# Writing out the first and last turns of an eight-unit attention schedule, engine by engine

## The chip, the cores and the metric

The kernel runs on all eight cores of one Trainium2 chip. Each core takes one of eight sequences, and no data passes between cores. The metric is device time in microseconds of the slowest core, as the median of several executions. The profile shows one execution on its slowest core, core 5.

## The reference, cut to what matters

One transformer layer with adaptive layer norm: a gated linear attention with a delta rule, then a mixture of 16 experts of which four are chosen per token.

```python
h = _layernorm(x) * (1 + ca) + sa
qkv = h @ W_qkv.T;  z = h @ W_z.T                  # 16 key heads, 2 value heads each
beta = sigmoid(h @ W_b.T);  decay = exp(-softplus(h @ W_a.T + dt_bias) * exp(A_log))
q, k, v = split(causal_conv_of_4_taps(qkv));  k = k / max(norm(k), 1e-12)
def step(state, q_t, k_t, v_t, b_t, d_t):
    delta = (v_t - k_t @ state) * b_t
    state = state * d_t + outer(k_t, delta)
    return state, q_t @ state
x = x + ga * ((rmsnorm(o) * norm_w * silu(z)) @ W_out.T)
h = _layernorm(x) * (1 + cb) + sb
x = x + gb * (routed_experts(h) + shared_expert(h))
```

x is (8, 256, 256), so one core has 256 tokens of 256 features. 16 heads of 128 make qkv 8192 wide and z 4096 wide.

## The kernel before

The program is written with explicit engines and semaphores: each of the five engines gets its own list of instructions, and whoever needs a result waits on a semaphore. `adaln_layer` calls `attention_phase`, then `experts_phase`. Between the two all engines meet.

**Units and chunks.** The heads go in eight units of two heads (`UNITS`, 0 to 7). A head has two value heads, so most tiles are 128 x 512: four blocks of 128. The 256 tokens are two chunks of 128, numbered 0 and 1. Inside a chunk the recurrence is solved as a triangular system: for each unit the inverse of a 128 x 128 matrix is built by doubling, in `LEVELS` 2, 4, 8, 16, 32, 64, for chunk 0 and chunk 1 side by side.

**The steps of a unit.** TensorE's functions, with the lines on which their multiplications stand in the trace: `project` (L382, L383, L387) makes k, q, v0, v1, z0 and z1, each in two calls (b = 0, 1) of six multiplications, where weights and h are split into a high and a low part; `turn` (L401) transposes keys (Kt, Kback) and values; `spread_decay` (L413) copies the decays over all rows; `gram` (L425) multiplies keys with keys and queries; `start_inverse` (L432, through the helper `four`), `level` (L446) and `update` (L456, L459) build the inverse; `solve` (L477) and `residual` (L432) solve with two corrections, so that Y0, res1, Y1, res2, Y2 follow each other; `state` (L490) and `read_state` (L498) carry the state from chunk 0 to chunk 1; `outputs` (L432), `turn_outputs` (L512) and `project_outputs` (L523) make the result. `modulate` (L542) and `spread_gates` (L553) prepare what the end of the layer needs. `keep_busy` (L342) multiplies zeros into a bank that nobody reads: fillers. In the experts, L1438 is a filler of the same kind and L1445 the transpose of x.

ScalarE makes the high parts of weights (`split_high`, L689; `first_high_part`, L792), the last tap of the convolutions (`last_tap`, L695), key squares (L702), `key_back` (L708), `silu_z` (L726), and empties inverse and Y (L744, L752). VectorE does the other three taps (`convolve`, L982), `normalise_keys` (L995), the `scan` over the decays (L1003), `key_products` (L1022) and `query_products` (L1030), `first_level` (L1039), `level` (L1047), `take_residual` (L1054), `gate_outputs` (L1090), the gate arithmetic (`take_gates`, L1172 to L1179) and identity fills (`fill_identity`, L1121). GpSimd makes the low parts (`split_low`, L919), the identities added to the systems (L927) and the roots (L924, L941).

**Turns.** Each engine loops over `TURNS = range(UNITS + 6)`. A turn is one fixed list of steps; a step is written `at(i - 3, solve, 0, 1)`, which calls it for unit i - 3 if that unit exists. So one turn works on several units at different ages, and the first and last turns are the same list with steps missing. Some steps of unit 0 stand ahead of the loop, and some fillers and modulation steps are put in by conditions such as `if i == UNITS + 2`.

**Banks.** The results of TensorE go to eight banks of PSUM. Bank 0 collects the layer's sum; each of the other seven has a fixed cyclic order of users (`BANK_ORDER`), for example

```python
"A1": ["dec0", "q", "z0", "dec1", "gram1", "z1", "v1", "V1t"],
"P1": ["S", "QS", "PY0", "PY1", "Ot0", "Ot1"],
```

Two semaphores per bank count its uses: `filled` and `emptied`. `count(step, n)` gives the place of a use, `n * len(order) + i`; `wait_free` waits until all uses ahead of it are emptied. A use can't start before its predecessor in the bank is read. For unit 0, `FIRST_ROUND` changes A1's order to q, dec0, dec1, z0, gram1, and so on.

**Loads.** SyncE issues the loads: the weights of unit n wait until the projections of unit n - 2 are emptied, the output weights of unit n until the output projections of unit n - 2 are done (`projected[1]`), and expert weights go into the same tiles at the end, as does the last modulation block (`wmod_rest`), behind the outputs of unit 5.

Of the kernel before, what the change touches and what calls it, by code (L numbers as in the profile page):

```python
# [12 lines left out]
SEQS, T, P = 8, 256, 128  # L13
# [48 lines left out]
FIRST_ROUND = {"A1": ["q", "dec0", "dec1", "z0", "gram1", "z1", "v1", "V1t"]}  # L62
STEP = {s: (bank, i) for bank, steps in BANK_ORDER.items() for i, s in enumerate(steps)}

# [37 lines left out]
def attention_phase(nc, k, ins):  # L102
# [6 lines left out]
    with ExitStack() as ctx:  # L109
# [119 lines left out]
        def count(step, n):  # L229
            b, i = STEP[step]  # L230
            if n == 0 and b in FIRST_ROUND:
                i = FIRST_ROUND[b].index(step)
            return n * len(BANK_ORDER[b]) + i
# [45 lines left out]
        TURNS = range(UNITS + 6)  # L279
# [3 lines left out]
        def _(sp):  # L283
# [25 lines left out]
            for n in range(2, UNITS + 2):  # L309
# [28 lines left out]
        def _(pe):  # L338
            def keep_busy(times):

                for _ in range(times):
                    pe.matmul(bank("res1_0"), zeros[:], zeros[:].unsqueeze(1).broadcast_to([P, 4, P]),  # L342
                              start=True, stop=True)
# [226 lines left out]
            keep_busy(4)  # L570
            turn_decays()
            turn(0, "Kback")
            keep_busy(4)
            spread_decay(0, 0)
            spread_decay(0, 1)

            for i in TURNS:
                at(i - 3, read_state, "KS")
                at(i - 1, project, "q", 1) if i > 1 else None
                at(i - 2, level, 16, 0)  # L580
                at(i - 2, update, 8, 1)
                at(i - 1, turn, "Kt") if i > 1 else None
                at(i - 3, read_state, "QS")
                at(i - 2, level, 16, 1)
                if i < UNITS + 3:
                    at(i - 4, project_outputs, 0, 1)
                at(i - 3, solve, 0, 1)
                at(i - 2, update, 16, 0)
                at(i - 2, update, 16, 1)
                at(i - 4, project_outputs, 1, 0)  # L590
                at(i - 3, residual, 1, 1)
                at(i - 2, level, 32, 1)
                at(i - 1, project, "z0", 0)
                at(i - 1, project, "z0", 1)
                at(i - 1, turn, "Kback") if i > 1 else None
                at(i - 3, outputs, 0)
                at(i - 1, spread_decay, 1) if i > 1 else None
                at(i - 2, level, 32, 0)
                at(i - 3, solve, 1, 1)
                if i == UNITS + 2:  # L600
                    spread_gates(0, 0)
                at(i - 1, gram, 0)
                at(i - 2, update, 32, 1)
                at(i - 2, update, 32, 0)
                at(i - 3, residual, 2, 1)
                if i == UNITS + 2:
                    spread_gates(0, 1)
                at(i - 1, gram, 1)
                at(i - 2, level, 64, 1)
                at(i - 2, level, 64, 0)  # L610
                at(i - 1, project, "v0", 0)
                at(i - 1, project, "v0", 1)
                at(i - 3, solve, 2, 1)
                if i == UNITS + 2:
                    spread_gates(1, 0)
                at(i - 1, project, "z1", 0)
                at(i - 2, update, 64, 0)
                at(i - 2, update, 64, 1)
                at(i - 1, project, "z1", 1)
                at(i - 3, outputs, 1)  # L620
                if i == UNITS + 2:
                    spread_gates(1, 1)
                    keep_busy(1)
                at(i - 1, start_inverse, 1)
                at(i - 2, solve, 0, 0)
                at(i - 1, start_inverse, 0)
                at(i - 1, project, "v1", 0)
                at(i - 1, project, "v1", 1)
                at(i - 1, level, 2, 1)
                at(i - 1, level, 2, 0)  # L630
                if i == UNITS + 1:
                    modulate(0, 0)
                at(i - 2, residual, 1, 0)
                at(i - 1, turn, "V0t")
                at(i - 1, update, 2, 1)
                at(i - 4, project_outputs, 1, 1)
                at(i - 2, solve, 1, 0)
                at(i - 1, update, 2, 0)
                at(i, project, "k", 0) if i else None
                if i == UNITS + 1:  # L640
                    modulate(0, 1)
                at(i - 2, residual, 2, 0)
                at(i, project, "k", 1) if i else None
                at(i - 1, level, 4, 0)
                at(i - 3, turn_outputs, 0)
                at(i - 1, level, 4, 1)
                at(i - 1, turn, "V1t")
                if i == UNITS + 1:
                    modulate(1, 0)
                at(i - 2, solve, 2, 0)  # L650
                if i == UNITS + 1:
                    modulate(1, 1)
                at(i - 1, update, 4, 0)
                if i == UNITS + 2:
                    project_outputs(UNITS - 1, 0, 0)
                    project_outputs(UNITS - 1, 0, 1)
                    modulate(2, 1)
                    modulate(3, 0)
                    modulate(3, 1)
                    keep_busy(3)  # L660
                at(i - 3, turn_outputs, 1)
                at(i, spread_decay, 0) if i else None
                at(i - 1, update, 4, 1)
                if i < UNITS + 2:
                    at(i - 3, project_outputs, 0, 0)
                at(i - 1, level, 8, 0)
                at(i - 2, state)
                if i == UNITS + 1:
                    modulate(2, 0)
                at(i, project, "q", 0) if i else None  # L670
                at(i - 1, level, 8, 1)
                at(i - 1, update, 8, 0)
            keep_busy(8)

        @block.scalar
        def _(act):
# [146 lines left out]

            act.dma_start(k.x[:], ins["x"]).then_inc(x_in, 16)
# [25 lines left out]
            for i in TURNS:  # L850
                at(i - 4, split_high, "v0")
# [964 lines left out]
```

## Time and profile before

| what | us |
|---|---|
| median of three executions (396.93 to 398.32) | 397.83 |
| the profiled execution | 398.27 |
| its span on core 5 | 396.5 |
| spans of the eight cores | 393.5 to 396.5 |
| TensorE busy | 358.7 (90%) |
| VectorE busy | 293.1 (74%) |
| ScalarE busy | 261.8 (66%) |
| GpSimd busy | 213.2 (54%) |

A busy time counts an instruction from its start to its end, and TensorE's overlap one another. The lost 1.77 us between span and time lie around the program. A granted clock of 1.00 is 2.4 GHz, 0.50 is 1.2 GHz; a mean between them is a mixture of the two. The first record of the clock in this execution stands some 17 us into the span; before that the clock is read from the pace of equal instructions.

### The profile page before, as it was taken

To read this page: it belongs to the slowest core of one execution; us is meant where nothing else is said; L and a number is where in the kernel's file an instruction comes from. 1 tells how busy PE (TensorE), PEld (TensorE's weight loads), DVE (VectorE), ACT (ScalarE), POOL (GpSimd) and SP (SyncE) were. 2 spreads that over 40 slices of the span, in tenths; PEclk is the share of its full clock that TensorE was granted. 3 is DMA by queue.
4 is the path that set the end of the run, shared out by engine and by line. 5 is a ranking of instruction groups with operands and counts; after the bars stand their busy time and mean duration, and the time that the engine had idled before them with its cause. 6 is when DMAs were issued, how large, how long until landed. Compare 5 with 4: busy or idle time off the path is not lost. (4 is left out here: it accounts for less than half of the span.)

```text
span 396.5 us, 9177 instructions; the slowest of 8 cores (393.5 to 396.5 us)
## 1 busy us (share of the span) xinstructions
PE 358.7 (90%) x3386; PEld 319.1 (80%) x3386; DVE 293.1 (74%) x625; ACT 261.8 (66%) x702; POOL 213.2 (54%) x188
## 2 busy tenths in 40 slices
PE   8845888999999999999999999998979878999995
PEld 5514776988998999998999999997867647899895
DVE  3872976997997987889799699797342457666865
ACT  3561475688877878788788787787643425486553
POOL 0441564654783784574575478364040417589844
PEclk9975988999999999999999999999999999999999
DMA  7910040040040050032005007201710009900000
GB/s 187 323 43 0 2 163 0 2 162 2 4 162 2 2 209 6 2 102 114 2 12 207 2 2 229 69 2 55 266 55 0 2 2 302 334 2 1 2 1 28
DMA packets 8684, 30.33 MB, mean 76 GB/s; under 512 B 1920, under 2 KB 2656, under 8 KB 7488
## 3 DMA queue, kind: packets, MB, share of 16 engines
q1 hardware_dynamic: 8352, 29.22, 22.1%
q8 instruction: 28, 0.46, 0.5%
q10 hardware_dynamic: 288, 0.52, 0.4%
q14 instruction: 16, 0.13, 0.1%
HBM read 29.47 MB, written 0.26 MB: 75 GB/s over the span
## 5 line engine op out<-in xcount | busy, mean ns | idle before, releaser
L919 POOL TENSOR_TENSOR Wl<-W,Wh 128x512 fp32r<-128x512 f32 x48 | 63.8, 1336 | 33.2 <-ACT Wh L689 25.8
L927 POOL TENSOR_TENSOR U<-Araw,ident 128x512 f16<-128x512 f32 (+1 forms) x32 | 40.6, 1280 | 43.2 <-DVE Araw L1022 43.2
L382 PE MATMUL ps<-hh,Wh 128*128 128x256 f32 x192 | 59.1, 328 | 4.8 <-DVE E L1003 2.5
L744 ACT ACTIVATE XZ<-ps 128x512 f16<-128x512 f32 x80 | 47.9, 601 | 7.9 <-PE ps L459 7.8
L383 PE MATMUL ps<-hh,Wl 128*128 128x256 f32 x192 | 52.3, 293 | 0.0
L382 PEld LDWEIGHTS ps<-hh,Wh 128*128 128x128 f32 x192 | 38.3, 200 | 8.4 <-issue 5.1
L982 DVE SCALAR_TENSOR_TENSOR rawv<-ps,W,rawv 128x255 f32<-128x255 f32 (+2 forms) x96 | 41.6, 473 | 0.9
L752 ACT ACTIVATE Y<-ps 128x512 f32<-128x512 f32 x48 | 28.8, 600 | 20.0 <-PE ps L477 16.0
L1047 DVE TENSOR_TENSOR N<-ps,mlev 128x256 f16<-128x256 f32 x96 | 38.3, 415 | 3.4 <-PE ps L446 3.1
L387 PE MATMUL ps<-hl,Wh 128*128 128x256 f32 x192 | 40.3, 293 | 0.0
L941 POOL TENSOR_TENSOR oscale<-omean,half 128x4 f32<-128x4 f32 x16 | 17.2, 1078 | 40.8 <-ACT omean L784 40.8
L383 PEld LDWEIGHTS ps<-hh,Wl 128*128 128x128 f32 x192 | 38.7, 202 | 0.3
L432 PE MATMUL ps<-Y,U 128*128 128x128 f32 x256 | 35.3, 281 | 2.6 <-issue 2.6
L523 PE MATMUL ps<-WO,gated 128*128 128x256 f32 x128 | 34.7, 396 | 1.7 <-DVE gated L1090 1.7
L432 PEld LDWEIGHTS ps<-Y,U 128*128 128x128 f32 x256 | 31.6, 191 | 3.9 <-issue 3.4
L1003 DVE TENSOR_TENSOR_SCAN E<-ps,diagb 128x512 f32<-128x512 f32 x16 | 19.5, 1220 | 19.1 <-PE ps L413 19.1
L387 PEld LDWEIGHTS ps<-hl,Wh 128*128 128x128 f32 x192 | 31.6, 202 | 0.0
L689 ACT ACTIVATE Wh<-W 128x512 fp32r<-128x512 f32 x45 | 27.6, 631 | 0.0
L1401 PE MATMUL ps_ffn<-hh,Fh 128*128 128x256 f32 x96 | 25.9, 291 | 0.6 <-ACT hh L1514 0.6
L446 PE MATMUL ps<-XZ,U 128*128 128x64 f16 x384 | 24.7, 195 | 1.4 <-ACT XZ L744 1.4
L459 PE MATMUL ps<-XZ,N 128*128 128x64 f16 x384 | 25.7, 193 | 0.0
L523 PEld LDWEIGHTS ps<-WO,gated 128*128 128x128 f32 x128 | 22.1, 190 | 4.1 <-DVE gated L1090 2.2
(219 smaller groups left out, 1014.7 us busy)
## 6 DMA issues: line engine op xcount, KB each, us to landing
W<-in_wh SPq DMA_DIRECT2D x7, 1552.0 KB, 7.0
F_rest<-in_fw SPq DMA_DIRECT2D x16, 384.0 KB, 10.7
WO<-in_wo SPq DMA_DIRECT2D x8, 512.0 KB, 5.0
W<-in_fw SPq DMA_DIRECT2D x8, 384.0 KB, 7.1
W<-in_wh SPq DMA_DIRECT2D x1, 1280.0 KB, 9.7
late<-in_wmod_rest SPq DMA_DIRECT2D x1, 1024.0 KB, 7.6
esel<-in_esel SPq DMA_DIRECT2D x1, 528.0 KB, 10.0
On<-in_wmod SPq DMA_DIRECT2D x2, 256.0 KB, 5.3
```

The costliest lines, as they stand in the source:

```text
L382: pe.matmul(out, Wh[s][:, b, h, :], k.hh[:, h, :], start=(h == 0), stop=False)
L383: pe.matmul(out, Wl[s][:, b, h, :], k.hh[:, h, :], start=False, stop=False)
L387: last = pe.matmul(out, Wh[s][:, b, h, :], k.hl[:, h, :], start=False, stop=(h == KH - 1))
L432: last = pe.matmul(bank(step)[:, q * P:(q + 1) * P], left(q), right(q), start=True, stop=True)
L523: last = pe.matmul(yacc[:, c, :], gated[:, c, q * P:(q + 1) * P], of(WO, n)[:, b, v, :], start=False, stop=True, skip_group_check=True)
L689: act.activation(Wh[s][:], projection_weights(n, step), ACT.Copy).then_inc(high_done[s], 1)
L744: ins = act.activation(both, bank(step).rearrange("p (w j b) -> p w j b", w=2, b=b), ACT.Copy)
L752: empties(act.activation(Y[:, 4 * c:4 * c + 4, :].rearrange("p q n -> p (q n)"), bank(step), ACT.Copy), step)
L919: pool.tensor_tensor(Wl[s][:], projection_weights(n, step), Wh[s][:].bitcast(fp32), ALU.subtract) \
L927: pool.tensor_tensor(out[:, 4 * c:4 * c + 4, :], Araw[:, c].rearrange("p b v t -> p (b v) t"), k.ident[:].unsqueeze(1).broadcast_to([P, 4, ...
L982: last = dve.scalar_tensor_tensor(out[:, b, back:T], src[:, b, 0:T - back], tap(n, step, back, b), out[:, b, back:T], ALU.mult, ALU.add)
L1047: empties(dve.tensor_tensor(half(N[b][:], b, g, 0), columns(bank(step)[:, 0:256], b), mask, ALU.mult), step)
```

## The change

The loops over `TURNS` are replaced on TensorE, ScalarE, GpSimd and VectorE by three parts: explicit calls for the first turns, a short loop for the middle turns whose body has the old order, and explicit calls for the last turns. The explicit parts put the same steps in orders of their own, and change the number and place of fillers. The order of bank A1 at the start and of bank P1 at the end is changed to fit. `keep_busy` can now use any bank and waits until that bank is free. SyncE waits for both halves of an output projection before it loads the next output weights. No step of the computation is added or removed; the experts are as before. The diff, cut to its core:

```diff
-FIRST_ROUND = {"A1": ["q", "dec0", "dec1", "z0", "gram1", "z1", "v1", "V1t"]}
+FIRST_USES = {"A1": [("q", 0), ("z0", 0), ("dec0", 0)]}
+LAST_USES = {"P1": [("S", 7), ("Ot1", 6), ("QS", 7), ("PY0", 7), ("PY1", 7), ("Ot0", 7), ("Ot1", 7)]}
...
-                    sp.wait_ge(projected[1], n - 3)
+                    for c in range(CHUNKS):
+                        sp.wait_ge(projected[c], n - 3)
...
-            def keep_busy(times):
+            def keep_busy(times, step="res1_0", n=0):
+                wait_free(pe, step, n)
...
             pe.wait_ge(zeroed, 1)
-            keep_busy(10)
             modulate_first(0)
+            modulate_first(1)
             turn_x()
-            modulate_first(1)
-            keep_busy(2)
+            keep_busy(3, "k", 0)
+            project_decays()
             project(0, "k", 0)
             project(0, "k", 1)
-            project_decays()
+            keep_busy(9, "q", 0)
             project(0, "q", 0)
             project(0, "q", 1)
             turn(0, "Kt")
-            keep_busy(4)
+            keep_busy(2, "res1_0", 0)
             turn_decays()
+            keep_busy(7, "res1_0", 0)
+            project(0, "z0", 0)
+            project(0, "z0", 1)
+            keep_busy(10)
+            keep_busy(2, "res1_0", 0)
+            spread_decay(0, 0)
+            keep_busy(3, "res1_0", 0)
             turn(0, "Kback")
-            keep_busy(4)
-            spread_decay(0, 0)
+            keep_busy(2, "res1_0", 0)
             spread_decay(0, 1)
-            for i in TURNS:
...
+            gram(0, 0)
+            keep_busy(1, "res1_0", 0)
+            gram(0, 1)
+            keep_busy(1, "Xt1", 0)
+            project(0, "v0", 0)
...
+            keep_busy(3, "Y0_0", 0)
+            level(0, 8, 0)
+            level(0, 8, 1)
+            project(1, "q", 0)
...
+            keep_busy(1, "res1_1", 0)
+            outputs(0, 0)
+            residual(0, 1, 1)
...
+            for i in range(4, 8):
+                read_state(i - 3, "KS")
+                project(i - 1, "q", 1)
...
+            start_inverse(7, 0)
+            project(7, "z1", 1)
+            solve(6, 0, 0)
+            start_inverse(7, 1)
+            level(7, 2, 0)
+            outputs(5, 1)
...
+            solve(7, 0, 0)
+            modulate(0, 0)
+            spread_gates(0, 0)
+            residual(7, 1, 0)
+            project_outputs(5, 0, 1)
+            solve(7, 1, 0)
+            outputs(6, 1)
+            residual(7, 2, 0)
+            turn_outputs(6, 0)
+            solve(7, 2, 0)
+            project_outputs(5, 1, 1)
+            state(7)
+            keep_busy(2, "KS", 7)
+            turn_outputs(6, 1)
+            read_state(7, "KS")
+            read_state(7, "QS")
+            project_outputs(6, 0, 0)
+            solve(7, 0, 1)
...
+            outputs(7, 1)
+            project_outputs(6, 0, 1)
+            turn_outputs(7, 0)
+            project_outputs(6, 1, 1)
+            project_outputs(7, 0, 0)
+            project_outputs(7, 0, 1)
+            turn_outputs(7, 1)
+            modulate(2, 1)
+            modulate(3, 0)
+            modulate(3, 1)
+            project_outputs(7, 1, 0)
+            project_outputs(7, 1, 1)
-            keep_busy(8)
...
-            for step in AT_ONCE[1:]:
-                first_high_part(step)
+            take_softplus()
             last_tap(0, "k")
-            take_softplus()
+            first_high_part("q")
+            first_high_part("z0")
             take_decays()
+            silu_table()
+            split_high(0, "v0")
             last_tap(0, "q")
+            split_high(0, "z1")
             key_squares(0)
-            act.preload_act_table_set(SILU_SET)
             spread_split()
+            silu_z(0, 0)
+            key_back(0)
...
             accumulate_decays()
+            convolve(0, "q", 1)
+            convolve(0, "q", 2)
             floor_keys(0)
+            convolve(0, "q", 3)
             split_decays()
+            take_betas()
             normalise_keys(0)
-            take_betas()
-            for back in range(1, TAPS):
-                convolve(0, "q", back)
             scan(0, 0)
+            scan(0, 1)
+            key_products(0, 0)
...
+            convolve(1, "k", 1)
+            scan(1, 0)
+            level(0, 8, 0)
...
+            second_outputs(7)
+            gate_outputs(7, 0)
+            take_gates()
+            gate_outputs(7, 1)
+            take_modulation()
```

## Rows read from the trace of the kernel before

**Rows 1.** The head of the page: the span, and the granted clock in 40 slices.
```profile
span 396.5 us, 9177 instructions; the slowest of 8 cores (393.5 to 396.5 us)
...
PEclk9975988999999999999999999999999999999999
```

**Rows 2.** By stretches: us, busy PE, PEld, DVE, ACT, POOL, then clock, DMA, GB/s.
```profile
0.00:45.55 45.55, 31.47 (x126) 21.21 (x127) 27.05 (x62) 17.77 (x39) 15.32 (x16) 0.81 0.40 121
45.55:73.22 27.67, 22.91 (x245) 20.41 (x245) 21.67 (x48) 17.70 (x42) 15.79 (x13) 0.88 0.17 59
73.22:103.21 29.99, 28.57 (x329) 26.41 (x330) 26.31 (x58) 24.72 (x65) 16.72 (x14) 1.00 0.15 55
103.21:264.75 161.54, 160.11 (x1759) 149.90 (x1757) 138.96 (x296) 130.61 (x365) 100.34 (x86) 1.00 0.20 69
264.75:290.09 25.34, 23.01 (x275) 20.55 (x273) 15.17 (x35) 17.92 (x50) 7.20 (x8) 1.00 0.37 126
290.09:321.01 30.92, 26.11 (x167) 21.02 (x165) 12.42 (x22) 10.70 (x40) 7.29 (x7) 1.00 0.06 18
324.07:396.50 72.43, 64.79 (x488) 59.01 (x488) 49.03 (x102) 42.38 (x102) 50.57 (x47) 1.00 0.28 92
```

**Rows 3.** Timeline, TensorE: the start of the inverse of units 0 and 7.
```profile
45.55 0.61 PE L432 MATMUL ps<-ident,XZ 128*128 128x128 f16 x8 [0.82 <-DVE XZ L1039]
...
264.75 0.39 PE L432 MATMUL ps<-ident,XZ 128*128 128x128 f16 x4
```

**Rows 4.** Timeline, TensorE, the opening: start, us, what, count, idle before.
```profile
0.99 4.45 PE L342 MATMUL ps<-zeros 128*128 128x512 f16 x10 [0.99 <-DVE zeros L1182]
...
17.32 0.39 PE L382 MATMUL ps<-hh,Wh 128*128 128x256 f32 x1
...
26.52 1.91 PE L342 MATMUL ps<-zeros 128*128 128x512 f16 x4
29.68 0.58 PE L413 MATMUL ps<-dsplit,dsel 96*128 96x256 bf16 x2 [1.25 <-DVE KQ L982]
...
38.00 3.51 PE L425 MATMUL ps<-KQ 128*128 128x256 f32 x8 [1.27 <-ACT KQ L708]
```

**Rows 5.** Timeline, VectorE, the opening.
```profile
24.82 0.67 DVE L995 TENSOR_TENSOR Ktok<-ps,kscale 128x512 f32<-128x512 f32 x1
...
26.93 2.60 DVE L982 SCALAR_TENSOR_TENSOR KQ<-ps,W,KQ 128x255 f32<-128x255 f32 x6
...
30.37 1.22 DVE L1003 TENSOR_TENSOR_SCAN E<-ps,diagb 128x512 f32<-128x512 f32 x1 [0.84 <-PE ps L413]
...
40.08 0.69 DVE L1022 TENSOR_TENSOR Araw<-ps,E 128x508 f32<-128x508 f32 x1 [6.12 <-PE ps L425]
```

**Rows 6.** Timeline, TensorE and VectorE, the first full turn.
```profile
53.22 1.22 DVE L1003 TENSOR_TENSOR_SCAN E<-ps,diagb 128x512 f32<-128x512 f32 x1 [1.06 <-PE ps L413]
...
62.21 0.55 PE L382 MATMUL ps<-hh,Wh 128*128 128x256 f32 x1 [0.21 <-DVE KQ L982]
...
64.91 0.66 PE L401 MATMUL ps<-ident,Ktok 128*128 128x128 f32 x4
...
66.30 1.22 DVE L1003 TENSOR_TENSOR_SCAN E<-ps,diagb 128x512 f32<-128x512 f32 x1 [2.91 <-PE ps L413]
```

**Rows 7.** Timeline, TensorE and VectorE, the last chain.
```profile
297.38 1.03 PE L523 MATMUL ps<-WO,gated 128*128 128x256 f32 x4
298.48 1.10 PE L490 MATMUL ps<-EY,Ktok 128*128 128x256 f32 x4
...
315.70 1.26 DVE L1175 TENSOR_SCALAR diagb<-gates 128x512 f32<-128x512 f32 x1
...
316.93 0.81 PE L342 MATMUL ps<-zeros 128*128 128x512 f16 x3
```

**Rows 8.** Timeline, TensorE: the closing fillers and the first fillers of the experts.
```profile
320.85 1.89 PE L342 MATMUL ps<-zeros 128*128 128x512 f16 x8
324.07 2.10 PE L1438 MATMUL ps_ffn<-N,ident 128*128 128x512 f16 x9 [1.33 <-PEq L109]
```

More of the change, by code:

```diff
@@ new lines, in _ @@
+            turn(1, "Kt")
+            keep_busy(2, "Y0_0", 0)
+            level(0, 16, 1)
+            update(0, 16, 0)
+            keep_busy(3, "Y0_0", 0)
+            level(0, 32, 0)
+            update(0, 16, 1)
+            keep_busy(1, "Y0_0", 0)
+            project(1, "z0", 0)
+            project(1, "z0", 1)
+            level(0, 32, 1)
+            turn(1, "Kback")
+            spread_decay(1, 1)
+            update(0, 32, 1)
+            update(0, 32, 0)
+            gram(1, 0)
+            gram(1, 1)
@@ new lines, in _ @@
+            update(1, 2, 1)
+            project(2, "k", 0)
+            update(1, 2, 0)
+            solve(0, 1, 0)
+            level(1, 4, 1)
+            project(2, "k", 1)
+            residual(0, 2, 0)
+            level(1, 4, 0)
+            update(1, 4, 1)
+            turn(1, "V1t")
+            solve(0, 2, 0)
+            update(1, 4, 0)
+            level(1, 8, 1)
+            spread_decay(2, 0)
+            state(0)
+            update(1, 8, 1)
+            level(1, 8, 0)
+            project(2, "q", 0)
@@ new lines, in _ @@
+            turn(2, "Kback")
+            solve(0, 1, 1)
+            spread_decay(2, 1)
+            update(1, 32, 1)
+            update(1, 32, 0)
+            gram(2, 0)
+            level(1, 64, 1)
+            gram(2, 1)
+            residual(0, 2, 1)
+            level(1, 64, 0)
+            project(2, "v0", 0)
+            project(2, "v0", 1)
+            update(1, 64, 1)
+            solve(0, 2, 1)
+            project(2, "z1", 0)
+            project(2, "z1", 1)
+            update(1, 64, 0)
@@ new lines, in _ @@
+            outputs(0, 1)
+            start_inverse(2, 1)
+            solve(1, 0, 0)
+            start_inverse(2, 0)
+            project(2, "v1", 0)
+            project(2, "v1", 1)
+            turn(2, "V0t")
+            level(2, 2, 0)
+            residual(1, 1, 0)
+            update(2, 2, 0)
+            project(3, "k", 0)
+            level(2, 2, 1)
+            turn_outputs(0, 0)
+            solve(1, 1, 0)
+            project(3, "k", 1)
+            update(2, 2, 1)
+            residual(1, 2, 0)
@@ new lines, in _ @@
+            solve(5, 1, 1)
+            level(6, 32, 0)
+            level(6, 32, 1)
+            gram(7, 0)
+            spread_decay(7, 1)
+            update(6, 32, 1)
+            outputs(5, 0)
+            update(6, 32, 0)
+            level(6, 64, 1)
+            residual(5, 2, 1)
+            gram(7, 1)
+            level(6, 64, 0)
+            project(7, "v0", 0)
+            solve(5, 2, 1)
+            update(6, 64, 1)
+            update(6, 64, 0)
+            project(7, "v0", 1)
+            project(7, "z1", 0)
@@ new lines, in _ @@
+            turn_outputs(5, 1)
+            update(7, 4, 1)
+            update(7, 4, 0)
+            solve(6, 2, 0)
+            project(7, "v1", 1)
+            level(7, 8, 1)
+            level(7, 8, 0)
+            state(6)
+            turn(7, "V0t")
+            update(7, 8, 0)
+            update(7, 8, 1)
+            read_state(6, "KS")
+            level(7, 16, 0)
+            read_state(6, "QS")
+            project_outputs(5, 0, 0)
+            level(7, 16, 1)
+            solve(6, 0, 1)
@@ new lines, in _ @@
+            update(7, 16, 0)
+            update(7, 16, 1)
+            residual(6, 1, 1)
+            level(7, 32, 1)
+            turn(7, "V1t")
+            level(7, 32, 0)
+            solve(6, 1, 1)
+            update(7, 32, 1)
+            update(7, 32, 0)
+            residual(6, 2, 1)
+            level(7, 64, 1)
+            level(7, 64, 0)
+            outputs(6, 0)
+            solve(6, 2, 1)
+            update(7, 64, 1)
+            update(7, 64, 0)
+            project_outputs(5, 1, 0)
@@ L951, in _ @@
             pool.wait_ge(ident_in, 16)
[L952 to L969 removed]
+            low_part(0, "k")
@@ L971, in _ @@
+            normalise_outputs(5, 1)
+            normalise_outputs(6, 0)
+            normalise_outputs(6, 1)
+            normalise_outputs(7, 0)
+            normalise_outputs(7, 1)
         @block.vector
```

954 lines of the change are left out of this document (739 added, 215 removed).

## The prediction

> **What bounds the kernel now.** I read the head of the page first: the span is 396.5 us, and the digits of the granted clock are 9 everywhere except in the first seven slices [rows 1]. So whatever is lost to the clock is lost in the first 70 us. Next I cut the span at the start of each unit's inverse, the two groups of TensorE multiplications by the identity: the first is at 45.55 us, the last of the eight at 264.75 [rows 3], and the table by stretches is cut there [rows 2]. The reader should see three regions. From 103.21 to 264.75 five turns take 161.54 us, 32.3 each, and TensorE is busy for 160.11 of them: it is the bound, and VectorE, with 138.96, has room. In the last two attention stretches TensorE is busy for 23.01 of 25.34 and 26.11 of 30.92 us: 7.14 us are idle. In the first two it is busy for 31.47 of 45.55 and 22.91 of 27.67 at a mean clock of 0.81 and 0.88, while 27.67 us is already less than a full turn because units 0 and 1 have no older unit beside them. After 324.07 the experts run for 72.43 us, which no edit touches.
>
> In the opening, one wait stands out: VectorE sits idle for 6.12 us before the first key product at 40.08 [rows 5]. It waits for the first gram, which starts at 38.00 [rows 4]. The gram needs the keys that ScalarE copies back, ScalarE does that after the SiLU of z0, and TensorE projects z0 only after both decay spreads, the second of which waits for a VectorE scan. So one order written by hand holds three engines.
>
> **The change, part by part.** The sum is made against the profiled execution: 398.27 us, of which 396.5 are the span. It stands 0.44 us above the median of 397.83.
>
> *Opening, up to the first inverse (45.55 us).* Three things move. (a) The three q convolutions, 2.60 us, go on VectorE from 26.93, behind the split of the decays, the keys at 24.82 and the betas [rows 5], to a place ahead of all three. VectorE's key chain grows by them, but the second scan, not the keys, ends last. ScalarE's high part of q goes behind the softplus and the first tap, which may cost q about 1 us. I take the end of q's convolutions at 24.6 to 25.7 instead of 29.5. (b) z0 goes ahead of the decay spreads, so SiLU and the key copy no longer hold the gram. A z0 projection takes 2.70 us at half clock, from 62.21 to 64.91 [rows 6], so about 1.4 at full. (c) Fillers: 10 go from the very start, and 40 stand between there and the first v0. A filler takes 0.44 us in the first group of ten [rows 4] and 0.24 in the last group of eight [rows 8], which is the half and the full clock. Dropping the first ten costs nothing: they end at 5.44 and the projection of q at 17.32 is the first that runs fast [rows 4]. Twelve fillers stand between z0 and the first spread, on the path: 2.6 to 5.2 us.
>
> The path is then q's convolutions, z0, twelve fillers, spread, scan of 1.22 us [rows 5], spread, scan, key product. At full clock: 24.6 + 1.5 + 2.6 + 0.3 + 1.3 + 0.4 + 1.3 = 32.0 instead of 40.08, a gain of 8.0. At half clock q ends at some 23.6, and the key turn, nine fillers of 0.43 and the turn of the decays put z0 at about 28.6: then 28.6 + 2.9 + 5.2 + 0.6 + 1.3 + 0.7 + 1.3 = 40.6, a loss of 0.5. From the key product on, the 5.5 us to 45.55 stay: one identity fill more on VectorE against a gram that ran slow, 3.51 us for both [rows 4]. Which value? Idle TensorE fell to half clock here: the four fillers from 26.52 take 0.48 each, behind waits [rows 4]. The fillers leave fewer such gaps, so I take a value near the fast end, less a part for the slowest of eight cores: **-6.5**.
>
> *First full turn (27.67 us).* VectorE waits 1.06 us for the spread of unit 1 and 2.91 for the second one [rows 6]. The first is filled by a convolution moved ahead of the scan (about 0.85). The second ends when z0 and the key turn are done; z0 at full clock gives 1.3. Nine fillers are put into the small level products and cost nothing where TensorE waits for ScalarE. Ends: 0, and 6.0 us, all of VectorE's idle time there (27.67 less 21.67) [rows 2]. **-2.5**.
>
> *Second turn and the middle.* 29.99 us with TensorE busy for 28.57, then 160.11 of 161.54 [rows 2]: any order of the same work ends at the same time. **0**, with -1.4 and +1 as ends for the second turn. The one filler there has a wait of its own; outputs and a residual stand behind it, which need the same unit's solution anyway.
>
> *Last two stretches (56.26 us).* Unit 7's inverse starts before its v1 projection, and output projections of units 5 and 6, the gate rows and the modulation fill the waits of the last chain. Two delays in the chain go: the last state at 298.48 stands behind an output projection of 1.03 us, and the last turn of outputs behind three fillers of 0.81 [rows 7]. Against that a turn of outputs, 0.45, and projections a few tenths longer than the waits they fill. VectorE's gate arithmetic goes after the first gating and hides under the normalisation of the last chunk; if that cover went, five operations, the longest of 1.26 us [rows 7], some 4 us, would move to the end. Ends: 0 and 7.14, TensorE's idle time. The serial chain from Y to residual to Y keeps some of it: **-4.5**.
>
> *The seam to the experts.* The eight closing fillers go. Before, they cover 320.85 to 322.74; nine more begin at 324.07 after all engines have met [rows 8]. Without them TensorE idles for some 3.1 us. At full clock this costs 0; at half the nine take 1.8 us more, and the turn of x stands behind them. After a shorter spell of waiting the clock fell in the first turn (0.88 in the mean). I take **+2.0**, with 0 and 2.5 as ends. The Trainium skill warns of just this in "TensorE: Matmul & The Clock Gate", section "HAM oscillation — how this bites in real kernels": a TensorE that waits between bursts falls back to the throttled clock and pays the warm-up again. The trace agrees in the opening (0.81 in the mean); by the rule the seam costs 1.8, by a clock that stayed up nothing.
>
> *SyncE, GpSimd, ScalarE.* SyncE waits for one more semaphore before each load of output weights. Behind that wait stand the later unit weights and the last modulation block. The output projection that it now waits for comes before the next unit's inverse, and the load is needed 20 us later: 0. GpSimd is busy for 100.34 of 161.54 us in the middle and 15.79 of 27.67 in the first turn [rows 2]; its splits are only re-sequenced, and no move adds an instruction: 0. The table load of ScalarE goes one place up: 0.
>
> Sum: -6.5 - 2.5 + 0 - 4.5 + 2.0 = -11.5, so 386.8 against 398.27 and 386.3 against the median. I say 386.5.
>
> **The rivals.** *Fillers in the way:* the clock is at half for part of the opening on the slowest core, and twelve fillers sized for full speed stand on the path. Then the opening gives 3 and the first turn 1.5: 398.3 - 3 - 1.5 - 4.5 + 2 = 391. For it: TensorE's waits, such as the 1.25 us before the spread at 29.68 [rows 4]. Against: more work around them now.
>
> *Everything lands:* opening -8, first turn -4.5, second turn -1, end -6, seam 0: about 379. For it: DVE's idle 6.0 us in the first turn; against: the seam.
>
> *Slower:* the clock never rises before the first v0, in the place where the ten opening fillers were taken out. Then the opening loses 0.5, the first turn pays its fillers and projections at half speed (about +3), the seam +2, and the last stretches give nothing since their chain is serial: about 403. It decides at the projection of q: if that still takes twice its time at some 20 us, this is the case. Against it: the old ten fillers ran at half clock to their end, and the clock rose only in the dense work after 12.6 us, which stays.
>
> *No change:* the explicit order wins in the opening what VectorE, 26.31 busy of 29.99 us in the second turn, then has to give back: 398.
>
> **How the numbers follow.** Forecast 0.52; fillers in the way 0.20; everything lands 0.14; slower 0.10; no change 0.04. About 0.3%, 1.2 us, can be told from no change. Faster 0.86, same 0.04, slower 0.10. The range goes from 378, just beyond the case in which all lands, to 395.5, beyond the case of the fillers with an end that gives nothing; it leaves out the slower case and a little on either side.
>
> **What would show it.** The first key product at 32 to 35 us with no long VectorE wait for a gram; the inverse of unit 0 near 39 and of unit 1 near 64; the middle turns still 32.3 us; unit 7's inverse to the last output projection near 52; a granted clock under 1 just after the seam. I am wrong if the middle turns lengthen, if the clock is at half through the twelve fillers, or if the first inverse comes after 43.

## The result, and the profile after

The changed kernel takes 387.76 us (median of four, 386.93 to 389.31) beside 397.85 for the kernel before: ratio 0.9754 [0.9718, 0.9789], some 10 us faster. The forecast was 386.5. The profiled execution is the slowest of the four, 389.31 us; its slowest core is core 6. Two kernels below (end_warm, before_z0q) ran on a chip on which the kernel before took 399.61 us, so theirs is read by the ratio.

The head of the page after, and its table by stretches, cut on core 6 at the same places as [rows 2]: the inverse of units 0, 1, 2 and 7, unit 7's first solve, and the end of the last output projection. Columns as there.

```profile
span 387.5 us, 9223 instructions; the slowest of 8 cores (380.6 to 387.5 us)
...
PEclk9999999999999999999999999999999766999999
```

```profile
0.00:39.72 39.72, 28.48 (x147) 19.49 (x147) 28.48 (x62) 18.55 (x41) 16.75 (x18) 1.00 0.47 138
39.72:64.75 25.03, 22.11 (x257) 18.39 (x258) 22.46 (x48) 16.21 (x40) 15.81 (x14) 1.00 0.21 65
64.75:93.80 29.05, 28.85 (x328) 26.26 (x325) 26.30 (x57) 25.28 (x66) 17.97 (x16) 1.00 0.19 57
93.80:253.90 160.10, 158.95 (x1744) 148.45 (x1744) 138.53 (x295) 130.04 (x364) 96.72 (x83) 1.00 0.23 70
253.90:276.84 22.94, 22.62 (x275) 20.37 (x275) 16.79 (x37) 17.36 (x43) 6.53 (x6) 1.00 0.46 137
276.84:307.73 30.89, 28.88 (x175) 22.38 (x174) 12.44 (x22) 12.59 (x50) 8.18 (x8) 0.96 0.06 19
307.73:387.50 79.77, 69.56 (x489) 62.86 (x488) 51.04 (x108) 42.49 (x102) 49.77 (x47) 0.91 0.27 83
```

Row by row against [rows 1, 2]: the opening is 5.83 us shorter, the first turn 2.64, the second 0.94, the middle 1.44, the stretch from unit 7's inverse 2.40, the last chain 0.03; the experts with the seam are 4.28 longer (75.49 before, from 321.01 to 396.50). Together 9.0 less, the difference of the two spans. The low digits of the clock have moved: they stood in the first seven slices and stand now in three slices around the seam.

Core 5 of the same execution shows what the end is without that:

```profile
275.50:305.15 29.65, 27.64 (x175) 21.68 (x174) 12.44 (x22) 12.59 (x50) 8.18 (x8) 1.00 0.07 19
305.15:380.60 75.45, 64.79 (x489) 59.03 (x488) 50.90 (x108) 42.41 (x102) 50.86 (x47) 1.00 0.29 88
```

Same instructions, clock 1.00 instead of 0.96 and 0.91: the last chain is 1.24 us shorter and the experts last as long as before. Four cores (0, 2, 3, 5) had no fall, core 4 one stretch at half clock, and cores 1, 6 and 7 two; the program ends with the slowest. In the other three executions the mean clock is under 1 on six, seven and eight cores, so which cores fall changes from one execution to the next.

TensorE in the opening (after, core 6; start, us, what, count, idle before):

```profile
18.77 0.39 PE L396 MATMUL ps<-hh,Wh 128*128 128x256 f32 x1 [0.83 <-POOL Wl L1362]
...
25.74 0.36 PE L396 MATMUL ps<-hh,Wh 128*128 128x256 f32 x1 [0.85 <-DVE KQ L1497]
...
27.25 2.76 PE L356 MATMUL ps<-zeros 128*128 128x512 f16 x12
29.85 0.38 PE L427 MATMUL ps<-dsplit,dsel 96*128 96x256 bf16 x2
...
32.33 1.03 PE L439 MATMUL ps<-KQ 128*128 128x256 f32 x4
...
39.72 0.61 PE L446 MATMUL ps<-ident,XZ 128*128 128x128 f16 x8 [1.20 <-DVE XZ L1556]
```

VectorE at the same time, and its second scan in the second turn (85.88):

```profile
22.91 1.78 DVE L1497 SCALAR_TENSOR_TENSOR KQ<-ps,W,KQ 128x255 f32<-128x255 f32 x4
...
24.73 0.87 DVE L1497 SCALAR_TENSOR_TENSOR KQ<-ps,W,KQ 128x253 f32<-128x253 f32 x2
...
30.74 1.22 DVE L1518 TENSOR_TENSOR_SCAN E<-ps,diagb 128x512 f32<-128x512 f32 x1 [1.64 <-PE ps L427]
32.60 1.22 DVE L1518 TENSOR_TENSOR_SCAN E<-ps,diagb 128x512 f32<-128x512 f32 x1 [0.63 <-PE ps L427]
...
33.99 0.68 DVE L1539 TENSOR_TENSOR Araw<-ps,E 128x508 f32<-128x508 f32 x1
...
57.64 1.22 DVE L1518 TENSOR_TENSOR_SCAN E<-ps,diagb 128x512 f32<-128x512 f32 x1 [0.26 <-PE ps L427]
...
85.88 1.22 DVE L1518 TENSOR_TENSOR_SCAN E<-ps,diagb 128x512 f32<-128x512 f32 x1 [0.23 <-PE ps L427]
```

The projection of q starts 1.45 us later than in [rows 4] and the first gram 5.67 us earlier. The key product comes at 33.99 instead of 40.08, and the 6.12 us of VectorE's idle time ahead of it [rows 5] are gone: what is left ahead of it are 1.64 us before the first scan and 0.63 before the second. The first scan waits for a spread that stands behind twelve fillers (27.25 to 29.85). In the turns, the 2.91 us before the second scan [rows 6] are 0.26.

The end (after, core 6, TensorE), where [rows 7, 8] stood:

```profile
304.50 3.23 PE L537 MATMUL ps<-WO,gated 128*128 128x256 f32 x8 [0.91 <-DVE gated L1607]
310.79 4.00 PE L2165 MATMUL ps_ffn<-N,ident 128*128 128x512 f16 x9 [3.06 <-PEq L119]
```

And on core 5:

```profile
303.16 1.99 PE L537 MATMUL ps<-WO,gated 128*128 128x256 f32 x8 [0.91 <-DVE gated L1607]
308.21 2.10 PE L2165 MATMUL ps_ffn<-N,ident 128*128 128x512 f16 x9 [3.06 <-PEq L119]
```

The waits are the same to 0.01 us; the durations are not. On core 6 the clock is at half already in the last projections, ahead of the seam: 3.23 us for eight instead of 1.99, then 4.00 for the nine fillers of the experts instead of 2.10.

### The profile page after: what moved, and what is told of

The parts are those of the page before. It is cut to its first block and busy times, and to the rows that moved or that the text cites. A ratio compares the mean times of both kernels' runs of the same rounds, so it can differ in the third digit from the quotient of the medians.

```text
span 387.5 us, 9223 instructions; the slowest of 8 cores (380.6 to 387.5 us)
## 1 busy us (share of the span) xinstructions
PE 359.4 (93%) x3406; PEld 318.2 (82%) x3406; DVE 296.0 (76%) x625; ACT 262.5 (68%) x702; POOL 211.7 (55%) x188
## 5 line engine op out<-in xcount | busy, mean ns | idle before, releaser
L396 PE MATMUL ps<-hh,Wh 128*128 128x256 f32 x192 | 56.7, 317 | 3.3 <-DVE KQ L1497 1.0
L1014 ACT ACTIVATE XZ<-ps 128x512 f16<-128x512 f32 x80 | 47.1, 601 | 9.3 <-PE ps L473 8.9
L397 PE MATMUL ps<-hh,Wl 128*128 128x256 f32 x192 | 50.2, 284 | 0.0
L396 PEld LDWEIGHTS ps<-hh,Wh 128*128 128x128 f32 x192 | 36.7, 191 | 6.8 <-issue 4.8
L401 PE MATMUL ps<-hl,Wh 128*128 128x256 f32 x192 | 38.6, 283 | 0.0
L397 PEld LDWEIGHTS ps<-hh,Wl 128*128 128x128 f32 x192 | 36.9, 192 | 0.2
L537 PE MATMUL ps<-WO,gated 128*128 128x256 f32 x128 | 35.7, 406 | 0.9 <-DVE gated L1607 0.9
L401 PEld LDWEIGHTS ps<-hl,Wh 128*128 128x128 f32 x192 | 29.9, 192 | 0.0
L2128 PE MATMUL ps_ffn<-hh,Fh 128*128 128x256 f32 x96 | 27.0, 301 | 0.6 <-ACT hh L2241 0.6
L1518 DVE TENSOR_TENSOR_SCAN E<-ps,diagb 128x512 f32<-128x512 f32 x16 | 19.5, 1220 | 10.2 <-PE ps L427 10.2
L2129 PE MATMUL ps_ffn<-hh,Fl 128*128 128x256 f32 x96 | 25.9, 290 | 0.0
```

The lines of the kernel that those rows point to most:

```text
L396: pe.matmul(out, Wh[s][:, b, h, :], k.hh[:, h, :], start=(h == 0), stop=False)
L397: pe.matmul(out, Wl[s][:, b, h, :], k.hh[:, h, :], start=False, stop=False)
L401: last = pe.matmul(out, Wh[s][:, b, h, :], k.hl[:, h, :], start=False, stop=(h == KH - 1))
L537: last = pe.matmul(yacc[:, c, :], gated[:, c, q * P:(q + 1) * P], of(WO, n)[:, b, v, :], start=False, stop=True, skip_group_check=True)
L1014: ins = act.activation(both, bank(step).rearrange("p (w j b) -> p w j b", w=2, b=b), ACT.Copy)
L2128: pe.matmul(up_bank(s, w), high[:, cols], hh[:, h, :], start=(h == 0), stop=False)
```

## The experiments

**Which part brings it: the opening or the end.** Each half of the change alone.

open_only:
```diff
 new opening and first turns, as in the changed kernel
-            for i in range(4, 8):
+            for i in range(4, UNITS + 6):
...
+            keep_busy(8)
-LAST_USES = {"P1": [...]}
+LAST_USES = {}
```


> New opening on every engine, old loop to the end, with the old closing fillers. Theory: the opening alone gives about 10 us (5.9 up to the first inverse, 2.6 in the first full turn, 1.0 to 1.3 in the second) and none of it is given back: 388 us, inverse of unit 0 near 39.5, middle turns 32.3 us, last two stretches 56.3 as before, granted clock 1.00 at the seam because the closing fillers are there. Rival (the gain is given back by the time the turns are full): 394 or more.

Measured: 388.88 us, ratio 0.9766 [0.9747, 0.9785]. By the ratio the opening alone is worth 9.3 us. The clock is at full on every core from the opening to the seam.

end_only:
```diff
 the opening and the loop of the kernel before, as far as the middle turns
+ the new end, and LAST_USES for bank P1
-            keep_busy(8)
```


> Old opening and loop, new end, no closing fillers. Theory: the end gives 3.5 to 5 us up to the last output projection, and the seam takes 1 to 4 of it back by the clock: 394 to 397 us. Rival (the end is worth as much as the opening): 390 or less. Rival (it gives nothing): 398.

Measured: 398.35 us, ratio 0.9997 [0.998, 1.0014]: a miss. Two things ate the gain, and both are in the trace. From the start of unit 6's inverse to the last output projection core 7 takes 85.0 us, where the kernel before takes 88.8 on the same core (232.7 to 317.7, and 229.6 to 318.4): 3.8 less. But then it falls to half clock, as six of its seven companions do in one or two stretches (table by stretches, end_only, core 7):

```profile
315.10:317.70 2.60, 2.58 (x7) 1.50 (x5) 0.00 (x0) 0.00 (x0) 0.00 (x0) 0.50 0.00 0
317.70:335.60 17.90, 13.35 (x52) 9.67 (x53) 9.95 (x28) 7.89 (x13) 7.00 (x7) 0.60 0.70 203
```

From the last projection to the end it takes 79.7 us, 4.3 more than before. The rest, some 3 us on this core, was lost before any step that was moved: its first inverse starts at 48.4 us instead of 45.3. That is taken up under the hardware below.

**Is it the clock at the end?** Fillers put back and taken out.

close8 and, on the kernel before, before_noclose:
```diff
 the changed kernel                        the kernel before
             project_outputs(7, 1, 1)
+            keep_busy(8)                 -            keep_busy(8)
```


> The changed kernel with only the eight closing fillers put back after the last output projection. Theory (the idle stretch at the seam lets the clock fall): cores no longer fall right behind the seam, the spread of the eight spans shrinks, 384.5 to 386 us. Rival (the clock falls already by the waits ahead of the last projections): as the changed kernel, 387.8. Rival (the cost behind the seam is not the clock): 387.8 with all clocks at 1.00.

Measured: 385.05 us, ratio 0.9673 [0.9653, 0.9692]: the eight fillers are worth 2.7 us. Half clock remains on four cores in the last projections alone.

> The kernel before with only its eight closing fillers taken out. Theory: the seam costs what it costs in the changed kernel, about 2 to 3 us on the slowest core: 399.5 to 401 us, with a granted clock under 1 behind the seam on some cores. Rival (the fillers hide nothing): 397.9.

Measured: 399.16 us, ratio 1.0027 [1.001, 1.0044]. The sign is right and the size small: without its closing fillers the old end loses about 1 us, with half clock behind the seam on six of eight cores and none in the last projections. On each of these six the way from the last projection to the end takes 76.7 us instead of 75.5. So the seam alone is not what the changed kernel pays.

warm_tail and warm_fill4:
```diff
+            keep_busy(4)
             project_outputs(7, 1, 0)
             project_outputs(7, 1, 1)
+            keep_busy(10)
...
 and for warm_fill4 alone, between z0 and the first spread:
-            keep_busy(10)
-            keep_busy(2, "res1_0", 0)
+            keep_busy(4)
```


> The changed kernel with four fillers in the wait ahead of the last two output projections and ten behind them. Theory: with the eight closing fillers alone some cores still fell for one stretch near 304 to 308 us, in the wait of 0.91 us for the last gating, and lost 2 to 2.5 us; with fillers there too all cores keep 1.00 up to the experts and the slowest core comes near 381.5: 383 us. Rival (the fillers stand in the way of the projections, or delay the meeting of the engines): 385 or more with clocks at 1.00. Rival (the fall near 304 is decided earlier): as with the eight closing fillers, 385.0.

Measured: 383.82 us, ratio 0.9646 [0.9623, 0.967], 3.9 less than the changed kernel. Its TensorE rows at the end (core 6):

```profile
302.43 1.02 PE L356 MATMUL ps<-zeros 128*128 128x512 f16 x4
303.49 2.00 PE L537 MATMUL ps<-WO,gated 128*128 128x256 f32 x8
305.32 2.32 PE L356 MATMUL ps<-zeros 128*128 128x512 f16 x10
```

The four fillers stand in the wait of 0.91 us and the projections take 2.00 us again. No core falls before the experts' end. Beside the 2.7 us of the eight closing fillers, these four and two more behind the projections are worth 1.2.

> The same, with four instead of twelve fillers between z0 and the first decay spread. Theory: the twelve hold the spread for 1.6 us after z0's bank is free (the scan waits 1.64 us for it), so 1.5 us less than the kernel with the warm tail: 381.5 us, first inverse near 37.5. Rival (these fillers keep the clock up): the clock falls in the opening, first inverse at 39 or later, 383 to 386.

Measured: 381.75 us, ratio 0.9599 [0.9574, 0.9624], the fastest version here. Eight fillers fewer in front of the first spread, 2.1 us less: at 0.24 us each they cost what they last, so they stood on the path. VectorE's row shows it (core 7): the first scan no longer waits.

```profile
27.93 0.67 DVE L1511 TENSOR_TENSOR Ktok<-ps,kscale 128x512 f32<-128x512 f32 x1
28.60 1.22 DVE L1519 TENSOR_TENSOR_SCAN E<-ps,diagb 128x512 f32<-128x512 f32 x1
30.46 1.22 DVE L1519 TENSOR_TENSOR_SCAN E<-ps,diagb 128x512 f32<-128x512 f32 x1 [0.63 <-PE ps L427]
```

**Order or fillers in the opening?** All fillers of the new opening out, on top of close8; and, from the other side, the order alone on the kernel before.

close8_nofill:
```diff
-            keep_busy(3, "k", 0)
...
-            keep_busy(9, "q", 0)
...
-            keep_busy(1, "Xt1", 0)
 all forty fillers up to the first v0; keep_busy(8) at the end as in close8
```


> The changed kernel with the eight closing fillers, but all 40 fillers ahead of the first v0 taken out. Theory (order and clock both count): the clock is at half for 10 to 17 us of the opening as in the kernel before, the first inverse comes 1 to 3 us later and the first full turn 1 to 2 us: 387 to 390 against 385.05. Rival (the opening's gain is the fillers' alone): 393 or more. Rival (the fillers stand in the way): 384 or less.

Measured: 386.48 us, ratio 0.9713 [0.9685, 0.9741]: 1.4 us more than close8, just under the 387 to 390 expected, and still far under the kernel before. The twelve ahead of the first spread alone last 2.76 us on the path, and that is saved; but without the fillers the clock is at half in parts of the opening on all eight cores. On six the record of the clock shows it. On cores 0 and 5, where that record begins only at 38.1 us, the pace of the projections shows it: most multiplications of q and z0 take 0.41 us, where at full clock they take 0.28. Core 1, with the record from 16.7 us on:

```profile
0.00:20.10 20.10, 10.04 (x42) 8.26 (x43) 11.15 (x30) 9.77 (x19) 4.23 (x8) 1.00 0.86 250
20.10:37.20 17.10, 12.29 (x46) 9.47 (x46) 13.45 (x28) 6.43 (x18) 9.40 (x8) 0.50 0.08 27
37.20:42.30 5.10, 2.63 (x23) 2.45 (x22) 5.10 (x6) 2.48 (x5) 4.45 (x4) 1.00 0.01 5
```

Even at half clock this core starts its first inverse at 42.3 us, before any core of the old kernel (43.6 to 45.6). But not all of its delay is the clock. Cores 0 and 5, at half up to 38.1 us, start theirs at 39.8 and 40.0, no later than the slowest core of close8 (40.1). What differs is VectorE's first level of the inverse, two operations: 0.75 us on cores 0 and 5, 2.9 on cores 1 and 2, 1.82 on all cores of close8. VectorE on core 0, then on core 1:

```profile
38.87 0.75 DVE L1547 TENSOR_TENSOR XZ<-U,m 128x512 f16<-128x512 f16 x2
...
39.24 2.90 DVE L1547 TENSOR_TENSOR XZ<-U,m 128x512 f16<-128x512 f16 x2
```

GpSimd's next subtraction starts 0.46 us behind them on core 0 (39.33) and 0.10 ahead of them on core 1 (39.14). So this run does not show what the clock alone costs in the opening.

before_z0first and before_z0q:
```diff
-FIRST_ROUND = {"A1": ["q", "dec0", "dec1", "z0", ...]}
+FIRST_ROUND = {"A1": ["q", "z0", "dec0", "dec1", ...]}
...
+            project(0, "z0", 0)
+            project(0, "z0", 1)
             spread_decay(0, 0)
...
 and for before_z0q besides, Kback behind the first spread, and on VectorE:
             accumulate_decays()
+            convolve(0, "q", 1)
+            convolve(0, "q", 2)
             floor_keys(0)
+            convolve(0, "q", 3)
             split_decays()
+            take_betas()
             normalise_keys(0)
-            take_betas()
-            for back in range(1, TAPS):
-                convolve(0, "q", back)
```


> The kernel before with one edit in the opening: z0 is projected ahead of the two decay spreads, with bank A1's order to match. Theory (the gram's wait for z0, through the key copy behind the SiLU, is the largest single stall): the gram starts 3 to 4 us earlier, at about 34, and 2.5 to 4 us are gained in all: 394 to 395.5. Rival (the stall only moves to the scans, which now wait for z0): 397 to 398.

Measured: 395.62 us, ratio 0.9952 [0.9932, 0.9972]: 1.9 us by the ratio, a fifth of the opening's gain and less than the 2.5 to 4 expected.

> The kernel before with unit 0's z projected ahead of its two spreads (before_z0first: 395.62 us), and in addition q's convolutions on VectorE ahead of the decay split, betas and keys, and Kback behind the first spread's scan. Theory: these few moves are the opening's gain, the first key product comes at 34 to 35 us instead of 40.08 and the whole at 392 to 393 us. Rival: VectorE's order does not matter once z0 is ahead of the spreads: 395 to 396 us, the first key product at 37 to 38 us.

Measured: 392.72 us beside 399.61, ratio 0.9816 [0.9787, 0.9844]: 7.3 us by the ratio, and not one filler added. VectorE's rows tell the two apart, first before_z0first (core 7):

```profile
26.56 2.60 DVE L984 SCALAR_TENSOR_TENSOR KQ<-ps,W,KQ 128x255 f32<-128x255 f32 x6
33.48 1.22 DVE L1005 TENSOR_TENSOR_SCAN E<-ps,diagb 128x512 f32<-128x512 f32 x1 [4.32 <-PE ps L413]
...
36.77 0.68 DVE L1024 TENSOR_TENSOR Araw<-ps,E 128x508 f32<-128x508 f32 x1
```

then before_z0q (core 6):

```profile
22.16 1.78 DVE L984 SCALAR_TENSOR_TENSOR KQ<-ps,W,KQ 128x255 f32<-128x255 f32 x4 [0.46 <-ACT KQ L697]
...
23.97 0.87 DVE L984 SCALAR_TENSOR_TENSOR KQ<-ps,W,KQ 128x253 f32<-128x253 f32 x2
...
32.38 1.22 DVE L1005 TENSOR_TENSOR_SCAN E<-ps,diagb 128x512 f32<-128x512 f32 x1 [1.79 <-PE ps L413]
...
33.97 0.69 DVE L1024 TENSOR_TENSOR Araw<-ps,E 128x508 f32<-128x508 f32 x1
```

z0 takes over q's bank in A1, so it starts when q's convolutions have emptied that bank. With z0 moved ahead alone, the wait moves with it: z0 starts at 29.3, and the first scan now waits 4.32 us for a spread behind z0. With the convolutions moved as well, and Kback with its four fillers put behind the first spread, z0 starts at 25.0 and the key product comes at 33.97, as in the changed kernel (33.99). The first inverse starts at 38.3 to 39.1 us on all eight cores, as early as in the changed kernel (38.1 to 39.7), though seven of them run 10.2 us of the opening at half clock. The convolutions' move without z0's was not tried.

**Does the end gain anything of itself?** end_warm: end_only with the fillers of warm_tail.
```diff
+            keep_busy(4)
             project_outputs(7, 1, 0)
             project_outputs(7, 1, 1)
+            keep_busy(10)
```


> The old opening and loop with the new end, as in end_only (398.35 us), now with four fillers ahead of the last outputs' projection and ten behind the attention's last work, so that TensorE does not idle there. Theory: the end's own order gained 1 to 2.6 us up to the experts, and the fall of the clock around the seam took it back; without that fall the whole comes to 394 to 395.5 us, still with the opening some 2 us late as in end_only. Rival: the end's order gains nothing of itself, and the fillers win back only what they do anywhere: 397 to 398 us.

Measured: 397.44 us beside 399.61, ratio 0.9942 [0.9919, 0.9965]. In microseconds this lies in the rival's range, but on that chip; by the ratio it is 395.5, at the upper edge of the theory and outside the rival. It is 2.2 us better than the kernel before while its first inverse is as late as in end_only (45.6 to 47.8). On core 1, whose clock stays at full across the seam, unit 6's inverse to the last projection takes 83.8 us (231.9 to 315.7) instead of 88.6 (229.5 to 318.1). So the new end gains 4.8 us with the clock held.

## Why the prediction was right, and where it missed

The total was right to 1.3 us against the median. In the profiled execution, the slowest of the four, the parts add up to -9.0 instead of -11.5: the clock at the end cost 5.5 us where 2.0 was put down, and the order of the second and third turn gave 1.2 where nothing was. That these two misses lie on opposite sides is luck.

- **Opening, -6.5, measured -5.8 on the slowest core.** The path that was worked out held: the gram no longer stands behind both spreads, and the key product at 33.99 lies within the 32 to 35 given. That path had q's convolutions at its head, then z0, and the two runs on the kernel before bear it out: z0's place alone gives 1.9 us, with VectorE's order 7.3. What the prediction costed as two moves, (a) and (b), is one, since z0 waits for the bank that q's convolutions empty. The twelve fillers were rightly put on the path; the rival that they would meet half clock did not come about, as the clock stayed at full.
- **First turn, -2.5, measured -2.6.** The number was right, the cause only in part. The second scan's 2.91 us of waiting are 0.26, as named, but that wait did not set the length of the turn. In the same execution of the kernel before, cores 1, 3, 4 and 7 keep full clock here and take 25.1 us in the old order, with a wait of 1.68 us (core 7, the table by stretches and VectorE):

```profile
45.31:70.39 25.08, 20.41 (x244) 17.79 (x245) 21.43 (x48) 17.94 (x43) 15.78 (x13) 1.00 0.21 65
...
63.48 1.23 DVE L1003 TENSOR_TENSOR_SCAN E<-ps,diagb 128x512 f32<-128x512 f32 x1 [1.68 <-PE ps L413]
```

  On core 5 the clock was at half from 54.8 to 58.2 and from 61.6 to 65.0 us. After, all eight cores are at full and take 25.0. So the 2.6 us are the clock's. Of the term, the 1.3 us for z0 at full clock are borne out (2.91 less 1.68); the 0.85 for the convolution put ahead of the first scan are not. Whether the nine fillers or the new order hold the clock here was not tried.
- **Second turn and middle, 0, measured -0.9 and -1.4.** The step that failed is "any order of the same work ends at the same time". The table by stretches showed 1.4 us of idle TensorE in the second turn, and I left it as an end of the range. The old second scan there waits 2.02 us for its spread, as in the turn before it (kernel before, VectorE, second turn):

```profile
94.84 1.23 DVE L1003 TENSOR_TENSOR_SCAN E<-ps,diagb 128x512 f32<-128x512 f32 x1 [2.02 <-PE ps L413]
```

  It is 0.23 after, and TensorE's idle time is 0.20 us instead of 1.42. That the one comes of the other is not shown, as in the first turn a like wait cost nothing. The middle's 1.44 us are its two edges: from unit 2's inverse to unit 3's 31.9 us instead of 32.2, from unit 6's to unit 7's, already in the new end's order, 31.2 instead of 32.3. The three turns between take 97.0 us in both kernels, as said.
- **Last two stretches, -4.5, measured -2.4 on core 6 and -3.6 on core 5.** With the 1.2 us that fell into the turn before, the new end gains 3.6 and 4.8, and end_warm gives 4.8 too. The size was right where the clock holds. Of the gate arithmetic I had said that it hides under the normalisation; it nearly does: its last operation and the last gating follow each other on VectorE without a wait (after, core 6, 303.10 and 303.70), while the turned outputs, at 302.37 for 0.66 us, are there by about 303.0. What these tenths cost was not tried.
- **The seam, +2.0 with 2.5 as its upper end, measured +4.3 on the slowest core, and 1.2 more in the last projections.** This is the step that failed most. I priced the nine fillers behind the meeting of the engines. But I also counted the three fillers ahead of the last turn [rows 7] as 0.81 us of delay that goes. In the old order, which has them, no core fell there, in before_noclose neither; in the new one cores 1, 6 and 7 fall at the last projections, behind the wait of 0.91 us and ahead of the seam. No run put these three back by themselves: that they held the clock is likely, not shown. Four fillers in that wait and ten behind the projections do hold it. before_noclose bounds the seam alone at about 1 us; warm_tail bounds both at 3.9. The Trainium skill's section "HAM oscillation — how this bites in real kernels" in "TensorE: Matmul & The Clock Gate" warns that a TensorE that waits between bursts falls back to the throttled clock. Core 4, which falls at 309.2 us behind the 3.06 us of waiting at the seam, agrees, and so do cores 1, 6 and 7, which fall already behind 0.91 us; cores 0, 2, 3 and 5 do not, with the same waits.
- **Slower, no change, everything lands.** None came. The clock stood at full from the projection of q on, where the slower case asked for half. "Everything lands", 379, is reached by no run; warm_fill4 with 381.75 comes nearest.

As a sum of ratios against 397.85: opening and first turns -9.3 (open_only, with the second turn's and the third's gain in it), new end at full clock -4.8 (warm_tail less open_only), the fall of the clock +4.3 (the changed kernel less warm_tail; 3.9 by the medians), together -9.8, where -9.0, -4.5 and +2.0 were put down.

Open stays why the clock falls on some cores and not on others that run the same order with the same waits, what the opening's clock is worth by itself, and how the end's gain is shared among its single moves.

## What to carry to other kernels

When a step is moved ahead, follow the buffer that it takes over to the instruction that empties it, and move that too; z0 alone gave 1.9 us, z0 with the convolutions 7.3. Fillers are a price on the path and a hold on the clock at once: count each group as what it lasts, then ask what the clock does without it, and size it to the wait that it fills (of twelve on the path eight were too many; four in a wait and ten behind the last work were worth 3.9 us). A wait that goes is not yet time that is gained: the first turn lost 1.4 us of VectorE's waiting at full clock and is as long as before, which only the cores that had kept the clock could show. On eight cores the slowest ends the program, so a fall of the clock that hits four of them costs as much as one that hits all.

## What the runs showed of the hardware

The clock fell behind a wait of 0.91 us on core 6 and not on core 5, and the cost reached 5.5 us (1.24 in the last projections, 4.3 behind them).

In end_warm and before_z0q the granted clock of cores 4 to 7 is 0.81 for 15.2 us of the experts (end_warm, core 4: 339.6 to 354.8 us). That is no mixture of the two levels: single multiplications of 256 columns there take 0.30 us, where they take 0.28 at full clock and 0.41 at half. These four cores take 77.5 to 77.7 us from the last projection to the end, the other four 75.4 to 75.7. In the kernel before, on that chip, cores 4 to 7 are the slower ones too, by 2.0 us in the mean, so the ratio sets like against like. What sets this clock was not tried.

In end_only and end_warm, on all eight cores, two conversions of the identity on VectorE take 2.36 us instead of 1.27, though no step was moved there. VectorE in end_only (core 7):

```profile
9.93 2.36 DVE L1358 CAST N<-ident 128x1024 f16<-128x1024 f32 x2
...
14.40 4.67 DVE L1358 CAST N<-ident 128x1024 f16<-128x1024 f32 x4
18.99 1.38 DVE L1215 SCALAR_TENSOR_TENSOR rawk<-ps,W,rawk 128x255 f32<-128x255 f32 x3
```

GpSimd in the same stretch:

```profile
10.48 1.26 POOL L1129 TENSOR_TENSOR Wl<-W,Wh 128x512 fp32r<-128x512 f32 x1 [3.94 <-ACT Wh L930]
```

The kernel before, VectorE and then GpSimd (core 7):

```profile
9.04 1.27 DVE L1121 CAST N<-ident 128x1024 f16<-128x1024 f32 x2
...
12.43 3.57 DVE L1121 CAST N<-ident 128x1024 f16<-128x1024 f32 x4
15.93 2.67 DVE L982 SCALAR_TENSOR_TENSOR rawk<-ps,W,rawk 128x255 f32<-128x255 f32 x6
```

```profile
9.60 1.83 POOL L919 TENSOR_TENSOR Wl<-W,Wh 128x512 fp32r<-128x512 f32 x1 [3.99 <-ACT Wh L792]
```

Before, GpSimd's subtraction lasts 0.57 us longer and the two conversions are undisturbed; in end_only it is the other way round. In both, the two together take nearly what they take one after the other: 2.36 us (9.93 to 12.29) and 2.39 (9.04 to 11.43), against 1.27 + 1.26 = 2.53. The Trainium skill, "SBUF — State Buffer", section "SBUF: two separate sides", says that VectorE and GpSimd share a port pair as an exclusive lock, and that, where a VectorE operation needs that pair, whichever starts second waits for the whole instruction of the other. These rows agree. The k convolution on core 7 thus starts at 18.99 instead of 15.93: 0.89 from a later start of the conversions, 1.09 and 1.10 from the longer ones. The four later conversions differ by core within one kernel too: before, they take 2.5 us on cores 4 to 6 and 3.6 on the others. The first two do not: 1.27 on all cores of the kernel before, 2.36 on all of end_only. What made GpSimd come first in these two kernels was not tried.
